# Regrouped start times of five sets of transfers in a two-layer transformer kernel: context loads, first score factors, q_rows stores, clearing of token_rows and shared expert weights

**Trace summary.** One profiled execution on the slowest core, in us unless ns is written; L12 is line 12 of the kernel. 1 busy time (PEld: TensorE's weight loads), 2 busy tenths in 40 slices (PEclk: granted clock), 3 DMA queues, 4 the chain that ended last, 5 costly groups with the idle time before them and its releaser, 6 DMA issues. The chain is left out here.

```text
span 2042.5 us, 35834 instructions
## 1 busy us (share of the span) xinstructions
PE 1935.2 (95%) x10539; PEld 1640.9 (80%) x10539; DVE 1516.6 (74%) x4525; ACT 1282.7 (63%) x3102; POOL 510.0 (25%) x835
## 2 busy tenths in 40 slices
PE   6899999999999999999999999999999998999992
PEld 6788888888888877888777888888888886777761
DVE  4587887887887698877648888888888874555555
ACT  3576767766766587888448777787777762222220
POOL 0000000000000277776202213223223212233331
PEclk9999999999999999999999999999999999999996
DMA  4524544444520310010428666566666543899994
GB/s 154 199 79 181 185 180 181 179 170 176 192 71 13 131 55 24 24 58 4 131 78 197 174 163 164 171 173 166 169 172 172 136 102 110 261 320 328 287 294 166
DMA packets 142451, 316.08 MB, mean 155 GB/s; under 512 B 22154, under 2 KB 88074, under 8 KB 133450
## 3 DMA queue, kind: packets, MB, share of 16 engines
q1 hardware_dynamic: 107946, 162.73, 26.4%
q0 software_dynamic: 34336, 151.32, 23.6%
HBM read 221.87 MB, written 92.08 MB: 154 GB/s over the span
## 5 line engine op out<-in xcount | busy, mean ns | idle before, releaser
L915 DVE TENSOR_TENSOR l_e_lo<-l_T,l_e_hi 128x512 fp32r<-128x512 f32 (+3 forms) x624 | 368.3, 618 | 190.4 <-ACT l_e_hi L1055 190.4
L1055 ACT ACTIVATE l_e_hi<-l_T 128x512 fp32r<-128x512 f32 (+1 forms) x624 | 317.5, 582 | 304.0 <-PE l_T L753 303.9
L753 PE MATMUL l_T<-ident,l_E 128*128 128x128 f32 (+1 forms) x2496 | 300.3, 269 | 5.0 <-DVE l_e_lo L915 4.6
L1047 ACT ACTIVATE l_E<-l_E,l_negm 128x512 f32<-128x512 f32 (+1 forms) x416 | 298.2, 729 | 9.9 <-DVE l_negm L899 9.8
L753 PEld LDWEIGHTS l_T<-ident,l_E 128*128 128x128 f32 (+1 forms) x2496 | 274.4, 140 | 21.1 <-issue 11.0
L737 PE MATMUL l_S<-l_ctxT_hi,l_q_hi 128*128 128x512 f32 (+3 forms) x624 | 267.1, 428 | 6.1 <-DVE l_mx L893 3.4
L767 PE MATMUL l_O<-l_e_hi,l_ctxN_hi 128*128 128x384 f32 (+1 forms) x704 | 250.4, 356 | 21.1 <-DVE xnT L945 17.6
L769 PE MATMUL l_O<-l_e_hi,l_ctxN_lo 128*128 128x384 f32 (+1 forms) x704 | 242.3, 344 | 0.0
L768 PE MATMUL l_O<-l_e_lo,l_ctxN_hi 128*128 128x384 f32 (+1 forms) x704 | 241.9, 344 | 0.0
L1645 ACT ACTIVATE s_sq<-s_ps 128x512 f32<-128x512 f32 (+1 forms) x364 | 215.7, 599 | 38.7 <-PE s_ps L1553 13.4
L739 PE MATMUL l_S<-l_ctxT_hi,l_q_lo 128*128 128x512 f32 (+3 forms) x624 | 237.4, 380 | 0.0
(11 more groups left out here) (303 smaller groups left out, 4008.6 us busy)
## 6 DMA issues: line engine op xcount, KB each, us to landing
token_rows<-zero POOLq DMA_DIRECT2D x56, 1024.0 KB, 4.2
ex_wgu<-in_wgu SPq DMA_DIRECT2D x101, 352.0 KB, 4.2
ex_wd<-in_wd SPq DMA_DIRECT2D x101, 192.0 KB, 5.2
l_side<-r_rows POOLq DMA_DIRECT2D x32, 564.1 KB, 4.5
ex_rows<-token_rows SPq DMA_DIRECT2D x101, 128.5 KB, 5.2
l_ctxT_raw<-in_ctxT SPq DMA_DIRECT2D x16, 722.0 KB, 6.0
l_ctxN_raw<-in_ctxN SPq DMA_DIRECT2D x16, 704.0 KB
l_rden_b<-rden_rows SPq DMA_DIRECT2D x48, 192.0 KB, 3.3
```

The costliest lines, as they stand in the source:

```text
L753: ins = pe.transpose(T_ps[c][0:w, 128 * j:128 * j + rows], E[0:rows, buffer_of(b, t), lo:lo + w], ident[0:rows, 0:rows])
L915: dve.tensor_tensor(e_lo[:, TB * c:TB * c + n, at:at + rows], T_ps[c][:, 0:128 * n].rearrange("p (j q) -> p j q", j=n)[:, :, 0:rows], e_hi ...
L1047: act.activation(E[0:rows, buffer_of(b, t), lo:lo + w], said, ACT.Exp, bias=negm[0:rows, t:t + 1], accum_out=den[0:rows, kk, c:c + 1]).the ...
L1055: act.activation(e_hi[:, TB * c:TB * (c + 1), at:at + rows], T_ps[c][:, :].rearrange("p (j q) -> p j q", j=TB)[:, :, 0:rows], ACT.Copy).th ...
```

**Timings so far.**

- time, median of 3 runs: 2041.58 us (2040.88 to 2044.3)
- profiled execution: time / span: 2044.3 us / 2042.5 us
- PE busy: 1935.2 us, 95%
- PEld busy: 1640.9 us, 80%
- DVE busy: 1516.6 us, 74%
- ACT busy: 1282.7 us, 63%
- POOL busy: 510.0 us, 25%
- mean granted TensorE clock: 0.989
- read from / written to HBM: 221.87 MB / 92.08 MB

**Reference program.**

```python
x = x + _L0_xattn_ref(_layernorm(x), ctx_1024, mask_BxS2_bf1, Wq, Wk, Wv, Wo)
x = x + _L0_ffn_ref(_layernorm(x), weight, rram_variation)
x = x + _L1_xattn_ref(_layernorm(x), ctx_1024, Wq, Wk, Wv, Wo, gq, gk)   # q and k are RMS-normalised
x = x + _L1_ffn_ref(_layernorm(x), gate_w, w_gate_up, w_down, ws_gate_up, ws_down)

# attention, per layer
q = (x @ Wq).reshape(B, T, H, HD); k = ctx @ Wk; v = ctx @ Wv
attn = softmax(q @ k / sqrt(HD)); out = (attn @ v) @ Wo

# experts: top 6 of 64, and 2 shared
comb = zeros((T, 64)).at[arange(T)[:, None], topk_ids].add(topk_w)
act = silu(g) * u * comb[:, :, None]
routed = einsum('tef,ehf->th', act, w_down)
```

**Modification.** Five things move; no arithmetic and no transfer is added or removed.

- In the stage for the queries, of both layers, the natural-order context of the first sequence (`load_N`) is issued ahead of the first four stores of `q_rows` instead of behind them.
- In layer 1's stage for the queries GpSimd loads the factors of the first three row tiles, and then stores the last two groups of `r_rows`, at once, instead of after 16 query heads have been copied.
- The 57 zero stores of `token_rows` were issued one at each fourth chunk from the start of the second sequence. Now 8 are issued in a row (9 in the seventh) when the first chunk of each of the first seven sequences has been read.
- The shared experts' weights are issued ahead of the first `rden` round trip of the last sequence instead of behind it.
- SyncE waits for these weights to land right behind their issue, and only then makes the four `rden` round trips of the last sequence; before, it waited for them after all four.

```diff
--- before.py
+++ after.py
@@ -394,7 +394,6 @@
             def _(pool):
                 pool.memset(ahead.ctxN_raw[:, KB - 1, :], 0.0).then_inc(padded, 1)
                 if rms:
-                    pool.wait_ge(st_s, H)
                     for tile in range(BUFS):
                         ahead.load_r(pool, r_in, 0, tile)
                     for n in (GROUPS_K - 2, GROUPS_K - 1):
@@ -404,19 +403,20 @@
 
             @block.sync
             def _(sp):
+                ahead.load_T(sp, ctxT_in[0])
+                if not rms:
+                    ahead.load_mask(sp, mask_in[0])
+                sp.wait_ge(padded, 1)
+                ahead.load_N(sp, ctxN_in[0])
+
                 def keep(s):
                     half, g = divmod(s, NG)
                     sp.wait_ge(st_late if half else st_s, HG * (g + 1))
                     sp.dma_start(qd[HALF * half:HALF * (half + 1), :, HG * Q * g:HG * Q * (g + 1)].rearrange("b c n -> c b n"),
                                  st[:, s % 2].rearrange("c b h q -> c b (h q)")).then_inc(kept[s % 2], 16)
 
-                ahead.load_T(sp, ctxT_in[0])
-                if not rms:
-                    ahead.load_mask(sp, mask_in[0])
                 for s in range(NG):
                     keep(s)
-                sp.wait_ge(padded, 1)
-                ahead.load_N(sp, ctxN_in[0])
                 if rms:
                     sp.wait_ge(sc_taken, 2)
                     sp.dma_start(sc_d.rearrange("b (h q) -> (b h) q", h=H), scT[:]).then_inc(sc_stored, 16)
@@ -586,7 +586,7 @@
 
 
 def attention_phase(k, tag, rms, X, xnT, ident, identR, part, ahead, qd, Bw, sc_rows, ctxT_in, ctxN_in, mask_in, r_in,
-                    following, routing, load_shared, shared_in, spent, rden_d):
+                    following, routing, load_shared, spent, rden_d):
 
 
 
@@ -677,15 +677,12 @@
                     spread(b, 1)
                     spread(b, 2)
                 spread(NB - 2, 3)
-                spread(NB - 1, 0)
                 if load_shared:
                     sp.wait_ge(ctxT_split, 3 * NB)
                     sp.wait_ge(ctxN_split, 3 * NB)
                     load_shared(sp)
-                for g in range(1, 4):
+                for g in range(4):
                     spread(NB - 1, g)
-                if load_shared:
-                    sp.wait_ge(shared_in, 32 * SHARED)
                 if following:
                     following.wait(sp)
                 for i in range(2):
@@ -702,9 +699,9 @@
                 pool.memset(den[:], 1.0).then_inc(zeroed, 1)
                 if following:
                     following.zeros(pool)
-                    for i in range(following.pieces):
-                        pool.wait_ge(scores_taken, SLOTS_B + 4 * i)
-                        following.clear(pool, i)
+                    for b in range(NB - 1):
+                        pool.wait_ge(scores_taken, SLOTS_B * b + 1)
+                        following.clear(pool, b, NB - 1)
                 if routing:
                     routing.constants(pool)
                 for s in spent:
@@ -1407,12 +1404,13 @@
     def zeros(self, pool):
         pool.memset(self.zero[:], 0.0).then_inc(self.zeroed, 1)
 
-    def clear(self, pool, i):
-
-        if i == 0:
+    def clear(self, pool, part, parts):
+
+        if part == 0:
             pool.wait_ge(self.zeroed, 1)
-        lo, hi = self.WIDTH * i, min(self.WIDTH * (i + 1), self.rows.shape[1])
-        pool.dma_start(self.rows[:, lo:hi], self.zero[:, 0:hi - lo]).then_inc(self.cleared, 16)
+        for i in range(self.pieces * part // parts, self.pieces * (part + 1) // parts):
+            lo, hi = self.WIDTH * i, min(self.WIDTH * (i + 1), self.rows.shape[1])
+            pool.dma_start(self.rows[:, lo:hi], self.zero[:, 0:hi - lo]).then_inc(self.cleared, 16)
 
     def wait(self, sp):
         sp.wait_ge(self.loaded, 64)
@@ -2218,7 +2216,7 @@
             spent.append(k.end_stage())
             if first:
                 first[0].close()
-        routing = load_shared = shared_in = None
+        routing = load_shared = None
         if experts:
             rows_d, results_d, out = experts
             routing = Routing(k, lambda name, shape, dt=F32: hold(held, f"m_{name}", shape, dt), X, ident, a["gateT"], rows_d)
@@ -2232,8 +2230,9 @@
                 for h in range(SHARED):
                     sp.dma_start(sgu[:, h], a["wgu"][ROUTED + h]).then_inc(shared_in, 16)
                     sp.dma_start(sd[0:FC, h], a["wd"][ROUTED + h]).then_inc(shared_in, 16)
+                sp.wait_ge(shared_in, 32 * SHARED)
         attention_phase(k, t, rms, X, xnT, ident, identR, part, ahead, qd, Bw, sc_rows, a["ctxT"], a["ctxN"], a["mask"],
-                        r_rows, following, routing, load_shared, shared_in, [s for _, sems in spent for s in sems], rden_d)
+                        r_rows, following, routing, load_shared, [s for _, sems in spent for s in sems], rden_d)
         rest.close()
         for stack, _ in spent:
             stack.close()
```

**Predicted.** TensorE was taken to set the pace, with DMA about half busy, so only transfers newly late or no longer late count. Terms +2 - 0.5 + 2, about +3.5 us, gave 2045.0 us, range 2038 to 2057.

**After the run.** New time over old: 1.0114, so slower.

The changed kernel took 2065.61 us (median of 4 runs, 2061.94 to 2070.76) beside 2042.65 us for the kernel before (4 runs; the page above had three of them): a ratio of 1.0114, 95% interval 1.009 to 1.0139, so about 23 us slower. Its profiled execution took 2065.57 us with a span of 2063.8 us, 21.3 us more than the span before. PE is busy for 1936.5 us (1935.2 before) and the same 316 MB are moved: no work was added, the span grew by waiting.

A forecast was written before the change was run, and what follows sets the result against it.

The forecast's parts named there:

- three places where a transfer might come late: Layer 1's first query store (+2 us), zero stores at seven sequence starts (+2 us), reciprocals held by shared weights (0 us).
- slower case: Attention: every burst of zero stores makes one reciprocal late by some 2 us, about 2058 us; chance of slower 0.42.
- groups of 8 MB: Start of seven sequences: 8 zero stores fill the DMA engines about 30 us, reciprocals seldom late, +2 us in sum.
- Layer 1's first store: Layer 1's queries: store lands some 3 us late for the ninth copy; with TensorE up to four buffers ahead, +2 us.
- Shared weights: Last sequence: SyncE holds the reciprocals back some 6 us, less than about 11 us spare, 0 us.
- The context load ahead of the stores in layer 0: Layer 0's query stage: only the context load moves ahead and later stores are freed of it, -1 to 0 us.

**Why the prediction was wrong.**

It forecast 2045.0 us, at most 2057, and 2065.6 us were measured. It had named three places where a transfer might come late. All three cost more than it said, two of them through another mechanism than it gave. Its own slower case (each group of zero stores makes one reciprocal late, about 2058 us) did not come about either: no reciprocal was waited for in layer 0.

**The main cause: the first 8 zero stores delayed the second sequence's queries.** The forecast was that groups of 8 MB would fill the DMA engines for some 30 us at the start of each of seven sequences and make some reciprocals a little late, 2 us in all. The filling was about right (23 us with the engines nearly always busy behind each of the second and third groups), the victim was wrong. In the first sequence the queues already carry 4.2 MB of SyncE's loads, the last of them the next sequence's queries, and the kernel before already waited 2.2 us for these: its spare time there was nil, whereas the reciprocals had 11 us. In the 27 us until the query load had landed, the zero stores put 6.2 MB more beside these 4.2; the load took 24.3 us to land, ScalarE waited 16.1 us in its program's order, and TensorE stood still for 16.0 us. The stretch up to the first sequence's result became 13.8 us longer. With only these 8 stores moved to the 24th chunk the wait fell to 2.3 us and the stretch to the 109.1 us that it took before. The other six groups cost nothing: the rest of layer 0's attention took 518.4 us in both kernels, although a reciprocal's way through DRAM did get slower (in the second sequence 8.6 us from the first leg's issue to the second's, 2.9 before). So the step that failed was to take the spare time of one consumer, the reciprocals, for that of all; a view of waits on DMA over the first 100 us would have shown the load that had none.

**Layer 1's first store: right mechanism, wrong size.** It was forecast that 2.2 MB of factors and 0.7 MB of context would make the first store 3 us late for the ninth copy, and that buffering would leave 2 us of it. The copy waited 6.9 us and the stage grew by 7.0 us (87.4 to 94.4). Two terms were mis-sized: the wait, and above all what buffering forgives. In the changed kernel the slow stretch behind the wait added nothing visible. In a single run with only the context load put behind the stores again the wait shrank to 3.3 us and the stage was still 6.5 us longer: 4.9 us had been lost by the last matmul of the norms, with a granted clock of 0.59 and 0.72 of full over the 10 us behind the pause, and 1.6 us more at the stage's end, where the clock fell once more for a reason that stays open. With the factors held back and the context load left early, the stage took 87.4 us again. The early factors (with the 82 KB of small stores that start behind them) are the cause; the context load only lengthens the wait.

**Shared weights: judged free, cost 5.2 us.** The forecast counted 6 us of delay against the 11 us of spare time that it had read off layer 0's first group of reciprocals. It left out a second wait that also came to stand ahead of the round trip, the one for the last split of the context. By the last sequence's start the round trip was due at 1644.6 us (29.1 us after it, as before); SyncE held it until 1657.2: 5.5 us for the split, 1.8 us for issuing, 5.3 us until the weights had landed, 12.6 us together. VectorE took the group 2.4 us late, TensorE waited 3.1 us, and then its clock was at the lower level:

```profile
1664.00:1669.00 5.00, 1.88 (x8) 1.40 (x7) 2.64 (x8) 3.75 (x10) 0.00 (x0) 0.85 0.60 177
1669.00:1674.00 5.00, 5.00 (x20) 4.91 (x19) 1.36 (x5) 0.55 (x1) 1.09 (x2) 0.50 0.49 147
```

These are stretches of the changed kernel; the third figure from the end is the granted clock, 0.50 (1.2 of 2.4 GHz), with 20 matmuls started in 5 us. With the wait for the weights alone moved back to the end, the same 5 us held 30 matmuls at 1.00, and the last sequence took 75.3 us instead of 80.6. In the four other kernels that kept this wait ahead the pause was 2.9 to 4.4 us, and the last sequence took 78.9 to 81.7 us.

**The context load ahead of the stores in layer 0: forecast -1 to 0, measured 0** (40.0 and 39.9 us).

The three stages add 26.0 us; 2.6 us of a start that happened to be shorter and 2.3 us behind the last sequence take the sum, with +0.2 elsewhere, to the 21.3 us between the spans. That the three are all is shown by the kernel with all three undone and the rest of the change kept: 2041.8 us, ratio to before 0.9992 (0.9976 to 1.0008).

The Trainium skill, *DMA: Bandwidth & Descriptors*, section "Queues, rings and completion order", says that each DMA engine takes turns between the queues that have work for it, packet by packet. This case's trace agrees for the 16 us from 82 to 98 us of the changed kernel, in which both queues had work throughout (packets, MB, share of the engines' time; q0 is GpSimd's queue, q1 SyncE's):

```profile
q0 software_dynamic: 688, 5.11, 75.7%
q1 hardware_dynamic: 701, 1.65, 26.1%
```

The packets are nearly equal in number, but those of the zero stores held about three times the bytes, so SyncE's queue, with the query load in it, got a quarter of the time. The Trainium skill, *TensorE: Matmul & The Clock Gate*, section "HAM oscillation — how this bites in real kernels", describes a wait on DMA after which TensorE's next work starts at the lower clock. The trace agrees, with 0.50 after each of the waits of 16.0, 6.1 and 3.1 us.

**What to carry to other kernels.**

Before large transfers without a deadline are moved, look for every transfer in flight there that somebody already waits for, even by 2 us. Here that one paid for all bytes moved beside it in full, while others with about 10 us to spare paid nothing. Spacing the added transfers does not help if they still come out beside it; starting them after it has landed does. A wait put into an issuing engine's program delays everything behind it by the sum of all waits now ahead. And a pause of TensorE can cost more than its own length, because of the slow stretch behind it, or no more than that; so its price is read from the length of the stage, and a wait that is only shortened may give back less than was cut from it.

**What the runs showed of the hardware.**

- The price of a pause did not follow its length. A wait of 3.3 us on VectorE cost 4.9 us in layer 1's query stage (and 1.6 us more were lost at the stage's end, behind a second fall of the clock), one of 6.9 us cost 7.0. In the last sequence a pause of 3.1 us cost 5.2, and pauses of 2.9 and 4.4 us in other kernels cost 3.5 and 5.2 to 6.3. In the case of 3.3 us the granted clock was 1.00 in the 5 us that held the wait, and 0.59 in the next 5.
- After the longest pause the lower clock cost nothing visible. The clock was 0.50 and 0.74 in the 9 us after the 16.0 us pause:

```profile
101.00:105.00 4.00, 2.39 (x6) 1.91 (x7) 3.25 (x10) 4.00 (x11) 0.00 (x0) 0.50 1.01 425
105.00:110.00 5.00, 5.00 (x25) 4.48 (x24) 4.79 (x16) 5.00 (x14) 0.00 (x0) 0.74 0.37 151
```

  Yet the stage lost 13.8 us, just what the pause had grown by (2.2 to 16.0). ScalarE was busy for all of these 9 us, as it was in the stretch that answers to it before (8.00 of 8 us), which fits that TensorE was not the limit there.
- The load's lateness followed the bytes beside it. Two query loads of 192 KB, at the end of about 4 MB of SyncE's own, landed in 8.4 us (median of three) with no zero stores, in 17.0 us with three (3.15 MB) and in 24.3 us with eight, of which 6.17 MB had moved by then; the mean rates were 336 and 385 GB/s in the last two. In time, 3.15 MB beside it made it 8.6 us later and 6.17 MB 15.9 us.
